# Edge sums of two groups turned raw by one set of transposes and split behind the turn; first bias inside its matmul; one SiLU over both halves

**Profiler page.** One profiled execution on the slowest core, in us unless ns is written; L12 is line 12 of the kernel. 1 busy time (PEld: TensorE's weight loads), 2 busy tenths in 40 slices (PEclk: granted clock), 3 DMA queues, 4 the chain that ended last, 5 costly groups with the idle time before them and its releaser, 6 DMA issues.

```text
span 1576.3 us, 35405 instructions
## 1 busy us (share of the span) xinstructions
PE 1556.1 (99%) x8172; PEld 1325.2 (84%) x8172; DVE 1373.1 (87%) x4032; ACT 1268.7 (80%) x2173; POOL 987.2 (63%) x558
## 2 busy tenths in 40 slices
PE   9999999999999999999999999999999999999996
PEld 8998888888888888888888888888888888888884
DVE  6666899899999998998998989899989898888886
ACT  3337888888888888888888888888888888888886
POOL 6247888887888888888888888887888700000001
PEclk9999999999999999999999999999999999999997
DMA  9954344444454444454445444545444423232322
GB/s 302 335 167 90 51 98 89 99 90 99 89 97 92 96 91 97 89 100 89 96 93 97 92 96 89 99 90 97 93 95 91 98 80 90 79 89 82 89 70 76
DMA packets 264354, 163.17 MB, mean 104 GB/s; under 512 B 173553, under 2 KB 231542, under 8 KB 264322
## 3 DMA queue, kind: packets, MB, share of 16 engines
q1 hardware_dynamic: 97922, 152.28, 33.6%
q0 software_dynamic: 166400, 10.51, 13.1%
HBM read 81.66 MB, written 80.19 MB: 103 GB/s over the span
## 4 chain that ended last, share of the span: by engine, by line
PE 98%; ACT 1%; DVE 1%; DMA 0%; issue 0%; ACTq 0%; SPq 0%; DVEq 0%
PE bank L618 11%; PE bank L616 11%; PE bank L617 11%; PE bank L600 6%; PE bank L644 6%; PE bank L647 6%; PE bank L646 6%; PE bank L648 6%; PE bank L602 6%; PE bank L601 6%; PE bank L645 6%; PE bank L629 6%; PE bank L544 5%; PE bank L657 4%; PE bank L520 2%; ACT y_rows L791 0%
## 5 line engine op out<-in xcount | busy, mean ns | idle before, releaser
L484 POOL DMA_INDIRECT node_sums<-sums_out,rows_out x400 | 898.3, 2246 | 211.6 <-issue 208.8
L730 ACT ACTIVATE h<-bank,b_col 128x500 f32<-128x500 f32 x400 | 271.4, 678 | 197.1 <-PE bank L618 196.8
L973 DVE TENSOR_TENSOR h_lo<-h,h_hi 128x500 fp32r<-128x500 f32 x400 | 271.8, 680 | 139.9 <-ACT h_hi L735 139.0
L618 PE MATMUL bank<-h_hi,w_lo 128*128 128x500 f32 x800 | 311.4, 389 | 0.0
L616 PE MATMUL bank<-h_hi,w_hi 128*128 128x500 f32 x800 | 311.2, 389 | 0.0
L617 PE MATMUL bank<-h_lo,w_hi 128*128 128x500 f32 x800 | 309.9, 387 | 0.0
L735 ACT ACTIVATE h_hi<-h 128x500 fp32r<-128x500 f32 x400 | 249.1, 623 | 17.9 <-ACT h L730 4.2
L760 ACT ACTIVATE h<-bank,b_col 128x500 f32<-128x500 f32 x400 | 248.0, 673 | 2.6 <-PE bank L648 1.9
L1049 DVE TENSOR_TENSOR h_lo<-h,h_hi 128x1000 fp32r<-128x1000 f32 x200 | 240.7, 1203 | 8.6 <-ACT h_hi L777 8.2
L1021 DVE TENSOR_SCALAR out_rows<-y_rows,mean,rstd 125x128 f32<-125x128 f32 x764 | 245.5, 377 | 0.0
L777 ACT ACTIVATE h_hi<-h 128x1000 fp32r<-128x1000 f32 x200 | 208.2, 1041 | 0.0
(11 more groups left out here) (111 smaller groups left out, 2867.8 us busy)
## 6 DMA issues: line engine op xcount, KB each, us to landing
x_in<-xT SPq DMA_DIRECT2D x200, 250.0 KB, 4.7
out<-out_rows SPq DMA_DIRECT2D x192, 250.0 KB
node_sums<-out_rows SPq DMA_DIRECT2D x30, 625.0 KB, 8.4
agg_in<-node_sums SPq DMA_DIRECT2D x200, 93.8 KB
edges<-edge_rows SPq DMA_DIRECT2D x50, 196.0 KB, 6.0
node_sums<-sums_out,rows_out POOLq DMA_INDIRECT x400, 4.8
out<-y_rows SPq DMA_DIRECT2D x8, 240.0 KB
yT<-target_rows SPq DMA_DIRECT2D x2, 195.3 KB
```

The costliest lines, as they stand in the source:

```text
L484: nc.gpsimd.indirect_dma_start(table, bass.IndirectOffsetOnAxis(ap=rows_out[:, b, u:u + 1], axis=0), sums_out[:, b, u, :], None, bounds_ch ...
L618: last = nc.tensor.matmul(o, w2_lo[:, t, cols], h1_hi[:, d, t, :], start=False, stop=(t == HALVES - 1))
L730: nc.scalar.activation(h2[:, m, :], l2_ps[m][:, 0:GROUP], ACT.Silu, bias=b2_col[:, m:m + 1]).then_inc(h2_ready, 1)
L973: nc.vector.tensor_tensor(h2_lo[:, d, m, :], h2[:, m, :], h2_hi[:, d, m, :].bitcast(F32), ALU.subtract).then_inc(h2_lo_ready, 1)
```

**Timings so far.**

| what | value |
|---|---|
| median of 3 runs | 1577.98 us |
| the profiled execution's own time | 1578.38 us |
| span of the profiled execution | 1576.3 us |
| granted TensorE clock over the span | 0.995 |
| TensorE busy | 1556.1 us (99%) |
| VectorE busy | 1373.1 us (87%) |
| ScalarE busy | 1268.7 us (80%) |
| GpSimd busy | 987.2 us (63%) |
| DMA, mean busy share of the 16 engines from 480 to 1540 us | 0.43 |
| DMA packets, of them under 512 B | 264354, 173553 |
| `agg_hi` part of the edge sums, VectorE, 125x192 | 310 ns each |
| `agg_lo` part of the edge sums, VectorE, 125x192 | 349 ns each |
| addition of x to the third layer's PSUM bank, VectorE, 128x500 | 730 ns each |
| first SiLU, ScalarE, 128x500, two in a group | 674 ns each |
| idle time of ScalarE before the second layer's SiLU | 124.3 us in 126 groups |

**Task.**

```python
agg_edge = jax.ops.segment_sum(edge_attr, dst, num_segments=100000)
h = silu(concatenate([x, agg_edge], axis=1) @ W1 + b1)   # 176 -> 256
h = silu(h @ W2 + b2)                                    # 256 -> 256
y = x + (x + h @ W3 + b3)                                # 256 -> 128
out = layernorm(y)                                       # over the 128 features
```

**Patch.** The edge sums are loaded into a tile in which each node has 128 columns: the sums of an even group in columns 0 to 47, those of the odd group behind it in 64 to 111, zeros in the rest. The load writes rows of 48 elements in place of 192. One set of four float32 transposes turns both groups at once, in every second step, on the raw sums; TensorE waits for both loads itself. In PSUM one group then lies on partitions 0 to 47 and the other on 64 to 111. ScalarE copies the rounded part to `aggT` on the same partitions, and VectorE subtracts it from PSUM and writes the rest to the other partitions. The rounding and the subtraction on the untransposed tile are gone. `aggT` has 112 rows, filled with ones at the start; row 48 of the edge weights holds the first bias, the rows behind it zeros, so the first layer's bias comes with the matmul over `aggT`. Both halves of the first layer lie in one PSUM tensor of two banks, and one SiLU without bias covers 1000 columns. GpSimd clears three more tiles at the start. `pairs(k)` counts the sets of transposes: half as many as groups.

```diff
@@ -44,7 +44,9 @@
 GROUP = NODES_P * NODES_J
-TURNED = NODES_P + 1
+TURN_ROWS = 64
+AGG_ROWS = TURN_ROWS + EDGE_DIM
+LOW, HIGH = slice(0, EDGE_DIM), slice(TURN_ROWS, AGG_ROWS)
 RING = 8
...
@@ -129,21 +135,20 @@
         ident = sb("ident", [128, 128])
-        ident_r = sb("ident_r", [NODES_P, TURNED], F32R)
         pick = sb("pick", [128, chunks + 1])
         first_exp, first_bits = sb("first_exp", [EDGE_TILE, 1], I32), sb("first_bits", [EDGE_TILE, 1], I32)
         first_over = sb("first_over", [EDGE_TILE, 1])
         zeros_n = nodes * EDGE_DIM // 128
         zero_cols = zeros_n // (2 * ZERO_PARTS)
         w1x_raw = sb("w1x_raw", [128, HID])
-        w1e_raw = sb("w1e_raw", [2 * EDGE_DIM, HID])
+        w1e_raw = sb("w1e_raw", [AGG_ROWS, HID])
         w2_raw = sb("w2_raw", [128, HALVES, HID])
         w3_raw = sb("w3_raw", [128, HALVES, NODE_DIM])
         w1x_hi, w1x_lo = sb("w1x_hi", [128, HID], F32R), sb("w1x_lo", [128, HID], F32R)
-        w1e_hi, w1e_lo = sb("w1e_hi", [2 * EDGE_DIM, HID], F32R), sb("w1e_lo", [2 * EDGE_DIM, HID], F32R)
+        w1e_hi, w1e_lo = sb("w1e_hi", [AGG_ROWS, HID], F32R), sb("w1e_lo", [AGG_ROWS, HID], F32R)
         w2_hi, w2_lo = sb("w2_hi", [128, HALVES, HID], F32R), sb("w2_lo", [128, HALVES, HID], F32R)
         w3_hi, w3_lo = sb("w3_hi", [128, HALVES, NODE_DIM], F32R), sb("w3_lo", [128, HALVES, NODE_DIM], F32R)
-        b1_col, b2_col = sb("b1_col", [128, HALVES]), sb("b2_col", [128, HALVES])
+        b2_col = sb("b2_col", [128, HALVES])
         silu_probe = sb("silu_probe", [128, 1])
@@ -166,9 +171,8 @@
         x_hi, x_lo = sb("x_hi", [128, 2, GROUP], F32R), sb("x_lo", [128, 2, GROUP], F32R)
-        agg_in = sb("agg_in", [NODES_P, AGG_RING, NODES_J, EDGE_DIM])
-        agg_hl = sb("agg_hl", [NODES_P, 2, NODES_J, 2, EDGE_DIM], F32R)
-        aggT = sb("aggT", [2 * EDGE_DIM, 2, GROUP], F32R)
+        agg_in = sb("agg_in", [NODES_P, AGG_RING // 2, NODES_J, 2 * TURN_ROWS])
+        aggT = sb("aggT", [AGG_ROWS, 2, GROUP], F32R)
         h1, h2 = sb("h1", [128, HALVES, GROUP]), sb("h2", [128, HALVES, GROUP])
@@ -215,7 +219,9 @@
-        bank = [ctx.enter_context(nc.psum_tensor(f"bank{i}", [128, 512], F32)) for i in range(8)]
+        l1_both = ctx.enter_context(nc.psum_tensor("l1_both", [128, HALVES, 512], F32))
+        bank = [l1_both[:, 0, :], l1_both[:, 1, :]]
+        bank += [ctx.enter_context(nc.psum_tensor(f"bank{i}", [128, 512], F32)) for i in range(2, 8)]
         l1_ps, l2_ps = bank[0:2], bank[2:4]
...
@@ -304,12 +310,14 @@
                 load_edges(c, c)
+            sp.wait_ge(w1e_cleared, 1)
             for dst, src in ((w1x_raw[:], W1[0:NODE_DIM, :]),
-                             (w1e_raw[0:EDGE_DIM, :], W1[NODE_DIM:, :]),
-                             (w1e_raw[EDGE_DIM:, :], W1[NODE_DIM:, :]),
+                             (w1e_raw[LOW, :], W1[NODE_DIM:, :]),
+                             (w1e_raw[EDGE_DIM:EDGE_DIM + 1, :], b1),
+                             (w1e_raw[HIGH, :], W1[NODE_DIM:, :]),
                              (w2_raw[:], W2.rearrange("(t p) n -> p t n", p=128)),
                              (w3_raw[:], W3.rearrange("(t p) n -> p t n", p=128)),
-                             (b1_col[:], b1), (b2_col[:], b2), (b3_col[:], b3)):
+                             (b2_col[:], b2), (b3_col[:], b3)):
                 sp.dma_start(dst, src).then_inc(weights_landed, 16)
@@ -346,14 +354,16 @@
                     if s.has(4 - AGG_RING):
-                        sp.wait_ge(agg_split, s.done(4 - AGG_RING))
+                        sp.wait_ge(aggT_done, s.pairs(4 - AGG_RING))
                     if not s.in_loop and s.group(4) == 0:
                         sp.wait_ge(dve_setup, NEEDS_READY)
+                        sp.wait_ge(agg_cleared, 1)
                     need = sp.value_load(tiles_needed[0:1, bass.ds(s.group(4), 1)], min_val=1, max_val=tiles)
                     sp.wait_ge(tiles_landed, need)
-                    sp.dma_start(agg_in[:, s.slot(4, AGG_RING), :, :].rearrange("p j c -> p (j c)"),
+                    at = s.slot(4, 2) * TURN_ROWS
+                    sp.dma_start(agg_in[:, s.slot(4, AGG_RING) // 2, :, at:at + EDGE_DIM],
                                  table[bass.ds(s.first_node(4), GROUP), :]
-                                 .rearrange("(p j) c -> p (j c)", j=NODES_J))\
+                                 .rearrange("(p j) c -> p j c", j=NODES_J))\
                         .then_inc(agg_landed[s.slot(4, AGG_RING)], 16)
...
@@ -400,6 +411,8 @@
             nc.gpsimd.memset(below[:], -1.0).then_inc(pool_setup, 1)
+            nc.gpsimd.memset(agg_in[:], 0.0).then_inc(agg_cleared, 1)
+            nc.gpsimd.memset(aggT[:].bitcast(F32), 1.0).then_inc(ones_made, 1)
...
@@ -636,10 +648,12 @@
                     pe.wait_ge(aggT_ready, s.done(0))
+                    if not s.in_loop and s.group(0) == 0:
+                        pe.wait_ge(ones_made, 1)
+                    if s.has(-1):
+                        pe.wait_ge(h1_ready, s.done(-1))
                     for m in range(HALVES):
                         cols = slice(m * 128, (m + 1) * 128)
-                        if s.has(-1):
-                            pe.wait_ge(h1_ready, s.done(-1, per=2, plus=m + 1))
                         o = l1_ps[m][:, 0:GROUP]
@@ -647,17 +661,16 @@
                             .then_inc(l1_done, 1)
-                if s.has(1):
-
-                    d = (s.off + 1) % 2
-                    pe.wait_ge(agg_split, s.done(1))
+                if s.has(1) and s.slot(1, 2) == 0:
+
+                    for k in (1, 2):
+                        pe.wait_ge(agg_landed[s.slot(k, AGG_RING)], s.landed(k, AGG_RING))
                     if s.has(0):
                         pe.wait_ge(aggT_ready, s.done(0))
                     for j in range(NODES_J):
-                        last = nc.tensor.matmul(
-                            aggT_ps[0:2 * EDGE_DIM, j * TURNED:(j + 1) * TURNED],
-                            agg_hl[:, d, j, :, :].rearrange("p h c -> p (h c)"),
-                            ident_r[:], start=True, stop=True)
+                        last = nc.tensor.transpose(
+                            aggT_ps[0:2 * TURN_ROWS, j * NODES_P:(j + 1) * NODES_P],
+                            agg_in[:, s.slot(1, AGG_RING) // 2, j, :], ident[0:NODES_P, 0:NODES_P])
                     last.then_inc(aggT_done, 1)
@@ -755,23 +768,20 @@
                         act.wait_ge(h1_lo_ready, s.done(-1))
-                    for m in range(HALVES):
-                        act.wait_ge(l1_done, s.done(0, per=2, plus=m + 1))
-                        nc.scalar.activation(h1[:, m, :], l1_ps[m][:, 0:GROUP], ACT.Silu,
-                                             bias=b1_col[:, m:m + 1]).then_inc(h1_ready, 1)
+                    act.wait_ge(l1_done, s.done(0, per=2))
+                    nc.scalar.activation(h1[:], l1_both[:, :, 0:GROUP], ACT.Silu).then_inc(h1_ready, 1)
                 if s.has(1):
                     d = (s.off + 1) % 2
-                    act.wait_ge(aggT_done, s.done(1))
-                    nc.scalar.activation(
-                        aggT[:, d, :].rearrange("p (j q) -> p j q", j=NODES_J),
-                        aggT_ps[0:2 * EDGE_DIM, 0:NODES_J * TURNED].rearrange("p (j q) -> p j q", j=NODES_J)
-                        [:, :, 0:NODES_P], ACT.Copy)\
-                        .then_inc(aggT_ready, 1)
+                    act.wait_ge(aggT_done, s.pairs(1))
+                    if not s.in_loop and s.group(1) == 0:
+                        act.wait_ge(ones_made, 1)
+                    rows = HIGH if d else LOW
+                    nc.scalar.activation(aggT[rows, d, :], aggT_ps[rows, 0:GROUP], ACT.Copy).then_inc(agg_hi_ready, 1)
                 if s.has(0):
                     d = s.off % 2
-                    act.wait_ge(h1_ready, s.done(0, per=2))
+                    act.wait_ge(h1_ready, s.done(0))
                     if s.has(-2):
...
@@ -996,14 +1004,6 @@
                         norm_part(None, k)
-                if s.has(2):
-
-                    d = s.off % 2
-                    dve.wait_ge(agg_landed[s.slot(2, AGG_RING)], s.landed(2, AGG_RING))
-                    if s.has(0):
-                        dve.wait_ge(aggT_done, s.done(0))
-                    nc.vector.tensor_copy(agg_hl[:, d, :, 0, :], agg_in[:, s.slot(2, AGG_RING), :, :])\
-                        .then_inc(agg_hi_ready, 1)
                 if first_half:
@@ -1029,11 +1029,6 @@
                 norm_part(4, 7)
-                if s.has(2):
-
-                    dve.wait_ge(agg_hi_ready, s.done(2))
-                    nc.vector.tensor_tensor(agg_hl[:, d, :, 1, :], agg_in[:, s.slot(2, AGG_RING), :, :],
-                                            agg_hl[:, d, :, 0, :].bitcast(F32), ALU.subtract).then_inc(agg_split, 1)
                 norm_part(5, 8)
@@ -1042,6 +1037,12 @@
                 norm_part(6, None)
+                if s.has(1):
+
```

(22 more changed lines are left out.)

**Estimate beforehand.** The prediction took TensorE to bound the part changed: about 0.30 us off each of 100 pairs, 30 us in all, with the other terms free, nearly even, absorbed or a few tenths of a microsecond, gave 1548 us, range 1542 to 1556.

**Outcome.** Change in run time: -1.6%.

| kernel | median, us | runs | lowest to highest, us |
|---|---|---|---|
| before | 1578.42 | 4 | 1577.78 to 1578.94 |
| changed | 1553.18 | 4 | 1551.87 to 1555.90 |

The changed kernel takes 0.9843 of the time before, with a 95% interval of 0.9825 to 0.9860: 25.2 us less. The profiled execution of the changed kernel is the slowest of its four, 1555.9 us with a span of 1554.1 us; before it was 1578.38 us with a span of 1576.3 us. So the two traces differ by 22.2 us.

What follows compares the result with a forecast made beforehand.

Steps and rivals of the forecast that it cites:

- the main term: TensorE's row in the node stage: the new turn takes about 0.30 us off each of 100 pairs, 30 us in all.
- The larger first-layer operand: First-layer matmuls on TensorE: growing from 96 to 112 partitions but not in columns, they were given no cost.
- The clears: Start of the kernel: clearing two tiles costs a few tenths of a microsecond.
- ScalarE's later start of the SiLU: ScalarE, each group: one SiLU starts about half a microsecond later, absorbed by about a microsecond idle before the second layer's SiLU.
- VectorE's work stays nearly even and off TensorE's path: VectorE: loses operations of 310 and 349 ns, gains a subtraction of about 730 ns; nearly even, off TensorE's path.
- The rival of the prediction: Edge-sum loads, 500 pieces each: TensorE waiting 0.5 us per pair gives 1598 us; held unlikely, chance of slower 0.05.

**Why the prediction was right.**

Right in direction and within its range: forecast 1548 us with 1542 to 1556, measured 1553.18. The saving was sized at 30 us and came out at 25.2. The size of the main term was right; some 10 us were lost again in places that the prediction had put at little or nothing, and the range held them narrowly: the slowest execution took 1555.90 us.

**The main cause, as forecast: TensorE's row of instructions got shorter.** TensorE has no gaps in the node stage, so the distance from one start to the next is the time. Four float32r products per group took 0.37 us of that row; four float32 transposes serve two groups and take 0.43 us. By the start of each step's first matmul, a step was 7.17 us before and alternates between 7.22 and 6.78 us after: 0.33 us less for a pair of groups, 32.7 us over the 196 steps compared, where 30 us had been forecast from the turn of y, whose four float32 transposes take 0.44 us. With only this turn replaced in the kernel before, and VectorE's split, the two SiLUs and the bias left as they were (that kernel leaves out the turn of the odd groups' sums), it took 1548.73 us beside 1577.79 us: 29.1 us less, from steps that are 0.30 us shorter for a pair. That is the forecast term. The bias row, the single SiLU, the packed tile and the moved split go with at most 0.03 us more per pair, 3 us in all, of unknown origin; taken together they cost more than that, for the changed kernel saves 25.2 us and not 29.1.

**The larger first-layer operand costs nothing**, as forecast: 112 partitions in place of 96 leave the distance from one of these matmuls to the next at 0.23 us.

**The clears were mis-sized.** The prediction put the clearing of two tiles at the start at a few tenths of a microsecond. They run beside VectorE's first casts, which took 1.68 and 1.37 us where they had taken 0.69 and 0.70. The node stage began 2.2 us later; with the two clears moved behind those casts they took 0.68 and 0.70 us again and 1.3 us came back in the trace; the kernel then took 1552.01 us, which the spread of its runs does not tell from 1553.18. The Trainium skill, "SBUF — State Buffer", section "Who interferes with whom", describes a pair of ports that GpSimd and a cast of VectorE in a two-port mode share by an exclusive lock, held for a whole instruction, so that the other waits. The trace agrees: in four executions the first cast started between 4.63 and 5.16 us and always ended at 6.57 or 6.58 us, 0.54 us behind the end of the first clear, and the second cast ended 0.54 us behind the end of the second.

**That ScalarE's later start of the SiLU is absorbed by its idle time holds for the steady state only.** There ScalarE's idle time took it up: no step of 7.22 or 6.78 us waits for ScalarE. At the first two groups there is no third and second layer to fill the time: one SiLU over both halves, then the copy, then the subtraction stood in front of the second group's first layer, TensorE was idle for 2.46 us, and the group started 1.2 us later than before. With the copy ahead of that one SiLU, 1.3 us came back: the second group started 3.69 us behind the first instead of 4.96, and the kernel took 1550.47 us.

**That VectorE's work stays nearly even and off TensorE's path is the step that failed.** The sum of durations is even: 310 and 349 ns away, 676 ns added. VectorE's busy time from 480 to 1190 us nevertheless rose from 91% to 98%. With the turn alone replaced and VectorE's instructions left as they were it was 94%, so nearly half of the rise was there with the shorter step alone. The rest came with the changed kernel, whose subtraction of the turned edge sums must now end before the next first layer, where the two old operations had a whole step to spare. In 13 steps, all while GpSimd still copies and scatters, TensorE waited for it, 4.3 us in all. With that subtraction cut to half its columns (416 ns) and nothing else touched, all late steps vanished and the kernel took 1550.38 us. With TensorE's wait moved three matmuls back instead, the late steps fell only from 4.3 to 2.8 us, part of it at the third layer: VectorE as a whole had become too full, and the early wait was only a part of it. With this wait, the moved clears and the earlier copy together the kernel took 1545.67 us, 33.2 us less than the kernel before.

One reason why even sums gave a fuller engine can be read from neighbouring starts on VectorE. Before, in a stretch free of GpSimd's copies:

```profile
1018.79 0.35 DVE L1035 TENSOR_TENSOR agg_hl<-agg_in,agg_hl 125x192 fp32r<-125x192 f32 x1
1019.06 0.67 DVE L1042 TENSOR_TENSOR x_lo<-x_in,x_hi 128x500 fp32r<-128x500 f32 x1
1019.65 1.19 DVE L1049 TENSOR_TENSOR h_lo<-h,h_hi 128x1000 fp32r<-128x1000 f32 x1
```

In the changed kernel, two steps one behind the other:

```profile
1226.50 0.68 DVE L1037 TENSOR_TENSOR x_lo<-x_in,x_hi 128x500 fp32r<-128x500 f32 x1
1227.20 0.68 DVE L1044 TENSOR_TENSOR aggT<-bank,aggT 48x500 fp32r<-48x500 f32 x1
1227.92 1.20 DVE L1050 TENSOR_TENSOR h_lo<-h,h_hi 128x1000 fp32r<-128x1000 f32 x1
1229.15 0.74 DVE L971 SCALAR_TENSOR_TENSOR yT<-bank,b_half,x_in 128x500 f32<-128x500 f32 x1
...
1232.78 0.68 DVE L1037 TENSOR_TENSOR x_lo<-x_in,x_hi 128x500 fp32r<-128x500 f32 x1
1233.48 0.67 DVE L1044 TENSOR_TENSOR aggT<-bank,aggT 48x500 fp32r<-48x500 f32 x1
1234.19 1.20 DVE L1050 TENSOR_TENSOR h_lo<-h,h_hi 128x1000 fp32r<-128x1000 f32 x1
1235.31 0.73 DVE L971 SCALAR_TENSOR_TENSOR yT<-bank,b_half,x_in 128x500 f32<-128x500 f32 x1
```

Before, each instruction starts 0.08 us before the one ahead of it has ended: 0.27 us behind a duration of 0.35, 0.59 behind 0.67. Around the new subtraction in the second of the two steps the starts are 0.70 and 0.71 us apart behind 0.68 and 0.67: no overlap on either side, some 0.2 us more of VectorE's time in each step than the durations say. The Trainium skill, "VectorE: DVE Perf Modes", section "Two Vector instructions with no wait between them", states that an instruction whose input or output starts in another group of 32 partitions than the last one read or written in the same memory starts only when all earlier ones have finished. The new subtraction reads at partition 0 or 64 and writes at the other, so the trace agrees.

The trace also holds a comparison that the change did not intend. The addition of x (L971) reads PSUM from partition 0, as it did before the change, and in 149 steps it stands right behind the split of h (L1050). Where the subtraction ahead of it read PSUM at partition 64, it starts 0.03 us behind the end of its predecessor, as at 1229.15; where the subtraction read at partition 0, it overlaps by 0.08 us, as at 1235.31. So it is in all 149: 99 steps are of the one kind, all without overlap, and 50 of the other, all with it. In the kernel before, and in the one with the turn alone replaced, all 149 overlap. The partition at which PSUM was last read thus decides there. For the subtraction itself, which changes partitions in every step, the same cause is likely and not shown apart.

**The rival of the prediction, that TensorE would wait 0.5 us per pair for the loads of the edge sums, did not occur.** The loads make about 75,000 more packets, but TensorE's list of waits in the changed kernel names no load of the edge sums, and the DMA share from 480 to 1190 us rose only from 0.49 to 0.52.

**What stays open.** In three profiled executions (the changed kernel, that with the later wait and that with the halved subtraction) the granted TensorE clock fell for a moment at the second group. Changed kernel, busy time by window, the granted clock being the third number from the end:

```profile
124.00:131.00 7.00, 3.83 (x19) 2.70 (x17) 2.22 (x5) 2.83 (x6) 6.09 (x4) 1.00 0.72 147
131.00:137.00 6.00, 5.29 (x15) 4.37 (x16) 2.40 (x3) 2.16 (x3) 2.49 (x2) 0.51 0.31 63
137.00:143.00 6.00, 6.00 (x26) 4.98 (x25) 4.08 (x5) 5.19 (x9) 5.40 (x4) 0.92 0.55 87
```

With the clears moved, where the same wait stands:

```profile
130.00:136.00 6.00, 5.60 (x27) 4.74 (x28) 3.31 (x5) 4.12 (x6) 1.95 (x2) 1.00 0.38 74
```

The clock was 0.51, the lower of its two levels, 1.2 GHz, in the first case and full in the second, with TensorE idle for about 2.5 us in both. That step took 8.39 us against 5.50, so the fall costs 2.9 us where it occurs, and it may account for part of the profiled execution being the slowest of its four; but with the copy moved, and with all three edits together, the profiled execution was the slowest of four without such a fall. Nor does the length of the idle time tell the cases apart: with the later wait TensorE was idle for 1.2 and 0.7 us and the clock fell, with the three edits together it was idle as long and the clock stayed. What decides is not settled.

**What to carry to other kernels.**

Where TensorE never waits, price each of its instructions by the distance from its start to the next one's, the slower matmul behind it included, and take the price of a new one from the nearest relative in the same trace: that gave 30 us where the turn alone measured 29.1. Then ask of every other engine not only how the sum of its durations moves but how much idle time it has left and by when its result is now wanted; an engine at 91% that reaches 98% gives late steps wherever a neighbour slows it. Look at the first groups of a pipeline by themselves, since a longer chain that hides in the steady state stands open there.

**What the runs showed of the hardware that was not expected.**

- Two clears by GpSimd (0.96 and 0.94 us when free) stretched VectorE's casts of 50x1000 beside them from 0.69 to 1.68 us and from 0.70 to 1.37 us, and the second clear itself took 1.45 us. Each cast ended 0.54 us behind the end of a clear, whenever it had started.
- On VectorE consecutive instructions overlap by about 0.08 us, but not around the one that reads PSUM at one partition offset and writes SBUF at another. A later instruction that reads PSUM at partition 0 loses its overlap too when the last read of PSUM started at partition 64 (99 of 99), and keeps it when that started at 0 (50 of 50).
- A load of 500 pieces of 192 bytes takes SyncE 866 ns to issue where one of 125 pieces of 768 bytes takes 293 ns (medians of 200 each).
- Four float32 transposes of 125x128 cost TensorE's row 0.43 us and the four float32r products of 126 columns 0.37 us: a set of the transposes costs a sixth more and serves two groups.
